# The last layer's routed experts fed by indirect transfers through device memory, and one clipped cross attention a unit deeper

## What was changed

The order becomes: routing, first half of the shared expert, routed experts, second half of the shared expert. Routing now yields for each token its two rows in a table of 8 x 320 rows (`idx`; an index beyond the table where the expert was full) and the two weights (`wsel`), and zeroes the table in device memory. During the first half GpSimd writes each token's row to its places with 32 indirect transfers of 128 rows. The routed stage loads the 320 rows of an expert with plain transfers, transposes them on TensorE, runs the expert, and stores its output rows. During the second half GpSimd fetches the rows back with 32 indirect transfers, and VectorE adds them, weighted, after the four token tiles of a unit. In `cross_heads` with clip the transposes stand four units behind the scores in place of three, and `ex` has six buffers in place of four; the other caller keeps its numbers, with one copy of the output moved by one step. The routed stage before is removed; of the one that takes its place only the new lines are shown.

```diff
+        self.rows_in = nc.dram_tensor("rows_in", (E * CAPACITY, D), F32, kind="Internal").ap()
+        self.rows_out = nc.dram_tensor("rows_out", (E * CAPACITY, D), F32, kind="Internal").ap()
...
+                if empty is not None:
+
+                    sp.wait_ge(s["zero"], 1)
+                    flat_rows = empty.rearrange("(p a) d -> p (a d)", p=P)
+                    W = flat_rows.shape[1]
+                    parts = range(0, W, 8 * D)
+                    for o in parts:
+                        sp.dma_start(flat_rows[:, o:min(o + 8 * D, W)], zero[:, 0:min(8 * D, W - o)]).then_inc(s["emptied"], 16)
+                    sp.wait_ge(s["emptied"], 16 * len(parts))
...
-                dve.tensor_scalar(slot[:, :, 0:E], before[:], -NO_SLOT, None, ALU.add)
-                dve.tensor_scalar(before[:], before[:], float(CAPACITY), None, ALU.is_lt)
-                dve.memset(slot[:, :, E:E + 2], NO_SLOT)
-                dve.drain()
-                dve.tensor_tensor(wgt[:, :, 0:E], tmp[:], before[:], ALU.mult)
-                dve.tensor_tensor(before[:], before[:], cum[:], ALU.mult)
-                dve.drain()
-                dve.tensor_tensor(slot[:, :, 0:E], slot[:, :, 0:E], before[:], ALU.mult)
-                dve.drain()
-                dve.tensor_scalar(slot[:, :, 0:E], slot[:, :, 0:E], NO_SLOT, None, ALU.add)
+                dve.tensor_scalar(cum[:], before[:], float(CAPACITY), None, ALU.is_lt)
+                dve.tensor_tensor(L[:], before[:], base[:].rearrange("p (a e) -> p a e", a=1).broadcast_to(flat), ALU.add)
+                dve.drain()
+                dve.tensor_tensor(wgt[:, :, 0:E], tmp[:], cum[:], ALU.mult)
+                dve.tensor_scalar(cum[:], cum[:], -1.0, -float(2 * E * CAPACITY), ALU.add, ALU.mult)
+                dve.drain()
+                dve.tensor_tensor(L[:], L[:], cum[:], ALU.add)
+                dve.drain()
+                for i in range(2):
+                    for src, dst in ((L[:], at), (wgt[:, :, 0:E], wsel)):
+                        dve.tensor_tensor(tmp[:], sel[:, i], src, ALU.mult)
+                        dve.drain()
+                        dve.tensor_reduce(dst[:, :, i], tmp[:], AX.X, ALU.add)
+                        dve.drain()
+                dve.tensor_copy(idx[:], at[:])
...
+            if beside is not None:
+                @block.gpsimd
+                def _(pool):
+                    beside(pool, sent)
...
+                        if more is not None:
+                            more(dve, n, sent)
...
+def dispatched_experts(c, name, rows_in, rows_out, got, inner, w_gate, w_up, w_down):
...
+        xr = st.sb("xr", [P, 2, SC, D])
+        xg = st.sb("xg", [P, 2, KC, C])
+        hT = st.sb("hT", [P, 2, MI, C])
         gated = st.sb("gated", [P, 2, C])
         w1 = st.sb("w1", [P, 2, 2, KC, inner])
         w2 = st.sb("w2", [P, 2, MI, D])
+        er = st.sb("er", [P, 2, SC, D])
         ps = st.ps("ps", [P, 8, 512])
+        names = ("w_in0", "w_in1", "x_in0", "x_in1", "turned", "xg", "up", "sil", "h", "down", "er", "stored0", "stored1")
+        s = {n: st.sem(n) for n in names}
+        PIECES = 1 + (C % P > 0)
+
+        def pieces(rows, tile, e, j):
+
+            first = rows[e * C:e * C + FULL * P, :].rearrange("(k p) d -> p k d", p=P)
+            pairs = [(tile[:, j, 0:FULL, :], first)]
+            if C % P:
+                pairs.append((tile[0:CW[-1], j, FULL, :], rows[e * C + FULL * P:(e + 1) * C, :]))
+            return pairs
+
         with nc.Block() as block:
             @block.sync
             def _(sp):
+                for e in range(E + 1):
                     j = e % 2
+                    if e < E:
+                        if e >= 2:
+                            sp.wait_ge(s["xg"], e - 1)
+                        load_weights(sp, pieces(rows_in, xr, e, j), s[f"x_in{j}"])
+                        if e >= 2:
+                            sp.wait_ge(s["down"], e - 1)
+                        load_weights(sp, [(w1[:, j, 0], w_gate[e].rearrange("(k p) m -> p k m", p=P)),
+                                          (w1[:, j, 1], w_up[e].rearrange("(k p) m -> p k m", p=P)),
+                                          (w2[:, j], w_down[e].rearrange("(k p) m -> p k m", p=P))], s[f"w_in{j}"])
+                    if e >= 1:
+                        sp.wait_ge(s["er"], e)
+                        for sb, row in pieces(rows_out, er, e - 1, 1 - j):
+                            sp.dma_start(row, sb).then_inc(s[f"stored{1 - j}"], 16)
                 for j in range(2):
+                    sp.wait_ge(s[f"stored{j}"], E // 2 * 16 * PIECES)
 
             @block.gpsimd
             def _(pool):
+                pool.memset(got[:], 0.0)
 
             @block.tensor
             def _(pe):
+                def turn(e):
+                    j = e % 2
+                    pe.wait_ge(s[f"x_in{j}"], (e // 2 + 1) * 16 * PIECES)
+                    if e >= 1:
+                        pe.wait_ge(s["xg"], e)
+                    for q in range(SC):
+                        for k in range(KC):
+                            last = pe.transpose(ps[:, k, q * P:q * P + CW[q]], xr[0:CW[q], j, q, k * P:(k + 1) * P], c.ident[0:CW[q], 0:CW[q]])
+                    last.then_inc(s["turned"], 1)
+
+                def up(e):
+                    j = e % 2
+                    pe.wait_ge(s[f"w_in{j}"], (e // 2 + 1) * 48)
+                    pe.wait_ge(s["xg"], e + 1)
+                    for m in range(MI):
+                        if e * MI + m >= 2:
+                            pe.wait_ge(s["h"], e * MI + m - 1)
+                        for g in range(2):
                             for k in range(KC):
+                                last = pe.matmul(ps[:, 2 + 2 * (m % 2) + g, 0:C], w1[:, j, g, k, m * P:(m + 1) * P], xg[:, j, k, :],
+                                                 start=(k == 0), stop=(k == KC - 1))
+                        last.then_inc(s["up"], 1)
+
+                def down(e):
+                    j = e % 2
+                    if e >= 1:
+                        pe.wait_ge(s["er"], e)
+                    pe.wait_ge(s["h"], (e + 1) * MI)
+                    for q in range(SC):
                         for m in range(MI):
+                            last = pe.matmul(ps[0:CW[q], 6 + q // 2, (q % 2) * D:(q % 2 + 1) * D], hT[:, j, m, q * P:q * P + CW[q]],
+                                             w2[:, j, m, :], start=(m == 0), stop=(m == MI - 1))
+                    last.then_inc(s["down"], 1)
+
+
+                turn(0)
+                up(0)
+                for e in range(1, E + 1):
+                    if e < E:
+                        turn(e)
+                        up(e)
+                    down(e - 1)
 
             @block.scalar
             def _(act):
+                def bring(e):
+                    act.wait_ge(s["turned"], e + 1)
+                    if e >= 2:
+                        act.wait_ge(s["h"], (e - 1) * MI)
+                    act.activation(xg[:, e % 2], ps[:, 0:KC, 0:C], ACT.Copy).then_inc(s["xg"], 1)
+
+                bring(0)
+                for e in range(E):
+                    for m in range(MI):
+                        q = e * MI + m
+                        act.wait_ge(s["up"], q + 1)
+                        if q >= 2:
+                            act.wait_ge(s["h"], q - 1)
+                        act.activation(gated[:, m % 2, :], ps[:, 2 + 2 * (m % 2), 0:C], ACT.Silu).then_inc(s["sil"], 1)
+                    if e + 1 < E:
+                        bring(e + 1)
 
             @block.vector
             def _(dve):
+                def store(e):
+                    j = e % 2
+                    dve.wait_ge(s["down"], e + 1)
+                    if e >= 2:
+                        dve.wait_ge(s[f"stored{j}"], e // 2 * 16 * PIECES)
+                    last = dve.tensor_copy(er[:, j, 0:SC // 2 * 2, :], ps[:, 6:6 + SC // 2, :].rearrange("p a (k d) -> p (a k) d", d=D))
+                    if SC % 2:
+                        last = dve.tensor_copy(er[0:CW[-1], j, SC - 1, :], ps[0:CW[-1], 6 + SC // 2, 0:D])
+                    dve.drain()
+                    dve.sem_inc(s["er"], 1)
+
+                for e in range(E + 1):
+                    if e < E:
                         for m in range(MI):
+                            dve.wait_ge(s["sil"], e * MI + m + 1)
+                            if e >= 2 and m == 0:
+                                dve.wait_ge(s["down"], e - 1)
+                            dve.tensor_tensor(hT[:, e % 2, m, :], gated[:, m % 2, :], ps[:, 3 + 2 * (m % 2), 0:C], ALU.mult).then_inc(s["h"], 1)
+                    if e >= 1:
+                        store(e - 1)
+
+
+def send_rows(pool, rows, idx, feat, sent):
+
+    for t in range(NT):
+        for j in range(2):
+            pool.indirect_dma_start(out=rows[:, :], out_offset=bass.IndirectOffsetOnAxis(ap=idx[:, t, j:j + 1], axis=0),
```

(195 more changed lines are left out.)

57 lines of the change are left out of this document (7 added, 50 removed).

## The program it belongs to

```python
def _L3_ffn_ref(x, router_w, rg, ru, rd, sg, su, sd):
    ...
    capacity = max(int(CAP_FACTOR * T / E), 1)
    xf = x.reshape(T, h)
    eps = jnp.finfo(x.dtype).eps
    xn = xf * jax.lax.rsqrt(jnp.mean(xf * xf, axis=-1, keepdims=True) + eps)
    logits = xn @ router_w.T
    probs = jax.nn.softmax(logits, axis=-1)
    topk_p, topk_i = jax.lax.top_k(probs, K)
    rw = topk_p / jnp.sum(topk_p, axis=-1, keepdims=True)
    one_hot = jax.nn.one_hot(topk_i, E, dtype=x.dtype)
    mask = one_hot.sum(1)
    wdense = (one_hot * rw[..., None]).sum(1)
    sel = mask.T.astype(bool)
    order = jnp.argsort(~sel, axis=1, stable=True)
    dispatch = order[:, :capacity]
    count = sel.sum(axis=1)
    valid = (jnp.arange(capacity)[None, :] < count[:, None]).astype(x.dtype)
    xg = xf[dispatch]
    gate = jax.nn.silu(jnp.einsum('ech,ehi->eci', xg, rg))
    up = jnp.einsum('ech,ehi->eci', xg, ru)
    eout = jnp.einsum('eci,eih->ech', gate * up, rd)
    w = jnp.take_along_axis(wdense.T, dispatch, axis=1)
    contrib = eout * (w * valid)[..., None]
    routed = jnp.zeros_like(xf).at[dispatch.reshape(-1)].add(contrib.reshape(-1, h))
    shared = jax.nn.silu(x @ sg) * (x @ su) @ sd
    return shared + SCALE * routed.reshape(b, s, h)
```

## Where the time went without the edit

| what | value |
|---|---|
| median of three runs | 7454.11 us (7443.41 to 7458.25) |
| profiled execution, its own time | 7451.6 us |
| profiled execution, span | 7449.9 us |
| mean granted TensorE clock | 0.901 |
| busy share of the span: PE, PEld, DVE, ACT, POOL | 78%, 47%, 51%, 30%, 12% |
| moved by DMA | 92.21 MB, HBM read 86.90 MB |

### Its profile

How to read it: one execution, slowest core, us unless ns; L and a number is a source line. 1 busy time by engine, 2 the same in 40 slices (tenths; PEclk the granted TensorE clock), 3 DMA queues, 4 the chain that set the end, 5 groups by cost and what they waited for, 6 DMA issues and landing times. The chain is left out here.

```text
span 7449.9 us, 78547 instructions
## 1 busy us (share of the span) xinstructions
PE 5811.9 (78%) x27070; PEld 3473.5 (47%) x27070; DVE 3830.3 (51%) x6276; ACT 2200.5 (30%) x3183; POOL 928.3 (12%) x658
## 2 busy tenths in 40 slices
PE   6777777799775278558877888788777877797998
PEld 3333322366454133235566666666643333454665
DVE  5566568411335739744555555555545554413343
ACT  3444478311431310022222222222134443210000
POOL 2011000000101114342211111111010101100000
PEclk9999989899996689878989999999999998898998
DMA  0000000000000000000000000000000000100100
GB/s 32 6 6 6 1 5 1 17 17 11 19 7 11 15 27 0 5 6 31 0 10 5 4 4 5 4 4 5 12 12 4 4 4 7 36 0 35 51 34 28
DMA packets 63736, 92.21 MB, mean 12 GB/s; under 512 B 11368, under 2 KB 48752, under 8 KB 62968
## 3 DMA queue, kind: packets, MB, share of 16 engines
q1 hardware_dynamic: 63480, 89.01, 3.6%
HBM read 86.90 MB, written 2.10 MB: 12 GB/s over the span
## 5 line engine op out<-in xcount | busy, mean ns | idle before, releaser
L656 DVE TENSOR_REDUCE l3x_s_negmax<-l3x_s_ps 128x1 f32<-128x1024 f32 x256 | 304.4, 1220 | 130.4 <-PE l3x_s_ps L461 130.2
L1062 PE MATMUL l0x_rho<-l0x_z,l0x_sel 128*77 128x512 f32 x616 | 301.8, 613 | 75.9 <-DVE l0x_z L1026 66.5
L656 DVE TENSOR_REDUCE l0a_negmax<-l0a_ps 128x1 f32<-128x1024 f32 x256 | 304.4, 1220 | 90.8 <-PE l0a_ps L461 89.5
L997 ACT ACTIVATE l0x_h<-l0x_feT,l0x_txb 128x1024 f32 x308 | 328.9, 1138 | 22.6 <-DVE l0x_z L1026 22.6
L626 ACT ACTIVATE l3x_s_pt<-l3x_s_ps 128x1024 f32<-128x1024 f32 x256 | 247.2, 1023 | 130.6 <-PE l3x_s_ps L521 130.1
L2695 PE MATMUL l3a_p_ps<-l3a_wsb,xT 128*128 128x512 f32 x512 | 242.4, 638 | 49.4 <-issue 41.0
L461 PE MATMUL l0a_ps<-l0a_part,l0a_qm 128*128 128x512 bf16 x512 | 171.3, 419 | 129.5 <-DVE l0a_negmax L656 76.7
L1354 DVE SCALAR_TENSOR_TENSOR x_res<-l0f_e_ps,l0f_wgt,x_res 128x256 f32<-128x256 f32 x128 | 61.9, 484 | 389.0 <-PE l0f_e_ps L1314 389.0
L461 PE MATMUL l3x_s_ps<-l3x_s_part,l3x_s_qm 128*128 128x512 bf16 x512 | 168.0, 412 | 114.2 <-DVE l3x_s_negmax L656 62.5
L1302 PE MATMUL l0f_e_ps<-xT,l0f_e_w 128*128 128x512 f32 x512 | 227.2, 598 | 10.1 <-DMA l0f_e_b<-in_l0f_b 10.1
L1302 PE MATMUL l3f_s_ps<-xT,l3f_s_w 128*128 128x512 f32 x512 | 223.4, 598 | 13.7 <-DMA l3f_s_w<-in_l3f_sd 13.7
(11 more groups left out here) (806 smaller groups left out, 12628.8 us busy)
## 6 DMA issues: line engine op xcount, KB each, us to landing
l0f_e_w<-in_l0f_W SPq DMA_DIRECT2D x16, 512.0 KB, 4.2
l3f_e_w<-in_l3f_g SPq DMA_DIRECT2D x8, 1024.0 KB, 5.0
l3f_e_w<-in_l3f_u SPq DMA_DIRECT2D x8, 1024.0 KB, 7.2
l3f_e_w<-in_l3f_d SPq DMA_DIRECT2D x8, 1024.0 KB, 9.6
l3a_wsb<-in_l3a_w SPq DMA_DIRECT2D x9, 512.0 KB, 3.4
l0a_w<-in_l0a_wqk SPq DMA_DIRECT2D x8, 512.0 KB, 3.2
x_res<-in_x SPq DMA_DIRECT2D x1, 2048.0 KB, 8.2
l1a_qkw_cs<-in_l1a_cs SPq DMA_DIRECT2D x2, 1024.0 KB, 7.2
```

Source lines behind the costliest of these rows:

```text
L656: dve.tensor_reduce(negmax[:, m // HC, m % HC, :], ps[:, bank:bank + 2, :], AX.XY, ALU.max, negate=True).then_inc(s["mx_done"], 1)
L997: last = act.activation(h[:, t % 2, k, :], feT[:, k, bass.ds(bi * S, S)], ACT.Tanh, bias=txb[:, k, bass.ds(bi * S2 + t, 1)])
L1062: last = pe.matmul(rho[0:S2, hf, :], sel[:, S2 - 1 - t:2 * S2 - 1 - t], z[:, t % 2, hf * 512:(hf + 1) * 512], start=(t == 0), stop=(t == S ...
```

## Forecast, written ahead of the run

TensorE was taken to bound the last stage. From 7454 us, 260 us gained in the routed stage and 30 us given back made 7224 us, range 7150 to 7285; faster 0.95, the same 0.01, slower 0.04.

## Timing with the edit

Faster: a run takes 2.7% less time than it did.

The changed kernel takes 7240.35 us (median of four runs, 7231.55 to 7241.67) where the kernel before takes 7448.76 us (median of four; the 7454.11 us given above is the median of three of them). The ratio is 0.9731, 95% interval 0.9719 to 0.9743: faster, by 208 us.

A forecast was written before the change was run, and what follows sets the result against it.

The forecast's parts named there:

- The new wait of TensorE on weights: Routed stage: weights requested only after the down product two experts earlier and its store; 14 us for six experts, 84 us.
- The 226 us of matmuls that stay: Routed stage: the experts' own arithmetic on TensorE stays on the path, 139.9 us up and 86.2 us down.
- The routed stage in place of 595 us: Last layer's routed experts: about 335 us in place of 595 us, 260 us gained, by dropping one-hot gathering, spreading and scattering.
- Given back: Costs of 30 us: shared expert's second half about 18, adding fetched rows 4 plus as much in stalls, routing 4.
- The indirect transfers hide: Shared expert's halves: 32 transfers fit in a half of 168 us, 5.2 us each, at an expected 2 to 4 us.
- the forecast's strongest way to end slower: Each indirect transfer holds GpSimd 9.5 us; 64 against 335 us of cover add 273 us, about 7497 us; slower 0.04.
- Clip's cross attention: Clipped cross attention's loop: 0 us, within a few; the copy stands behind the newest unit's exponential on ScalarE whatever the depth.

## Looking back

### Why the prediction was right

The forecast was 7224 us, 230 us below the kernel before; it was 7240 us, 208 us below. The main cause is shown: TensorE no longer gathers and scatters. In the routed stage its busy time fell from 546.6 to 248.3 us, because 321.6 us of one-hot matmuls are gone, 11.4 us of transposes came, and the matmuls that stay took 12 us longer; the stage fell from 583.9 to 350.2 us. VectorE's comparisons and splits went as well (243.6 to 39.3 us busy), but TensorE had stood still for only 37.3 of the 583.9 us, so TensorE's waits for them can't have been worth more than that. A kernel that sent and fetched the rows with nothing beside the transfers, and the shared expert uncut as before, was still 1.7% (126 us; ratio 0.9831, interval 0.9813 to 0.9849) faster than the kernel before. So the gain does not hang on the cover that the halves of the shared expert give to the transfers; that cover is worth another 70 us.

That the sum came within 16 us is in part luck: the routed stage gave 26 us less than forecast, while 7.5 us less were given back and the kernel before was 5 us faster in its median of four than the 7454 us that the sum began with.

Point by point:

- **The new wait of TensorE on weights, because they are asked for only after an earlier down product and its store; forecast at 14 us for each of six experts, 84 us.** The mechanism was right, the size 8 us too low. From the end of a down product to the start of the next up product it was 14.8 to 16.1 us, 92 us for the six. The rows, which the forecast had only beside the weights, were waited for first: 38.4 us of the stage's standing still ended on them and 58.4 us on the weights, the opening of the stage included. With an expert's rows and its gate and up weights asked for one expert (29.7 us) earlier, and the down weights waited for only by the down product, the gap was 1.8 us and the kernel 98 us faster, though these transfers landed no faster (8.9 us for the up weights after 8.1 us): the wait was due to the time of the request.
- **The 226 us of matmuls that stay, taken as they were.** Too small by 12 us. The up matmuls took 152.7 us for 139.9, and the traces put it on TensorE's clock. The one up product that began 0.84 us after the transposes took 17.47 us, at a granted clock of 1.00; the seven before which TensorE stood still for 7.6 to 9.1 us took 18.9 to 20.1 us. In one of these the granted clock was 0.50 in the first 2.7 us (6862.70 to 6865.40) and 0.99 in the rest (6865.53 to 6881.40): the two levels, 1.2 and 2.4 GHz. The longest of these matmuls took 903 ns, the median 432 ns. With the waits gone the granted clock of the stage was 0.97 in place of 0.85, and the up matmuls took 142.5 us. A wait costs the slow matmuls behind it too.
- **The routed stage in place of 595 us, forecast at 335 us, a gain of 260 us.** 350.2 us in place of 583.9 us, a gain of 233.7 us. The 595 us came from windows on round numbers, which began 12.8 us before the stage's first request, in the routing, and ended 1.7 us before its end; the 335 us left out the clock and put the wait 8 us too low, and the opening, the last store and the barrier were a few us cheaper than taken. This term is the furthest off.
- **Given back: 18 us for cutting the shared expert, 8 us for the additions, 4 us for routing.** 22.9 us for the first two together: the shared expert takes 183.18 + 186.15 = 369.33 us in two halves and took 346.47 us in one piece (6464.37 to 6810.84, its first weight request to the next stage's first instruction). Routing did not grow: 28.9 us, 29.3 us in the kernel before. So 22.5 us in place of 30 us.
- **The indirect transfers hide, at 2 to 4 us each against 5.2 us of cover.** They hide, at 1.28 to 1.30 us each; the 32 are issued in the first 42 us of a half of 183 us or more. The 2 to 4 us were a guess, and so were the 9.5 us for which each might hold GpSimd, the forecast's strongest way to end slower: GpSimd was busy for about 1.0 us with each.
- **Clip's cross attention: nothing, within a few us.** The loop did stay at 11.1 us for two units. The stage still ended 5.0 us sooner from its first clip to its last copy (179.3 to 174.3 us; 175.1 and 174.8 us in two further kernels with the same cross attention). Most of it is there by the eighth unit, whose clip comes 32.7 us after the first before and 28.7 us after. That the first units run further ahead because the first transpose comes later is argued from this; no run undid this part alone.

The sum closes on the traces: the last layer falls from 1001.5 us (6448.4 to 7449.9) to 789.4 us (6450.5 to 7239.9), 212.1 us, which is the 233.7 us less 22.9 us, with about 1 us from routing and normalizing. The 5 us of the cross attention are all but undone by stages that the change leaves alone: the clipped cross attention's first projection began 5.9 us later in the changed kernel's trace, and the last layer began at 6450.5, 6442.7 and 6448.4 us in the changed kernel and two further kernels whose code is the same up to there. So a few us between two spans are no effect.

### What to carry to other kernels

Where a one-hot matmul only moves rows, price the move as transfers: 128 rows of 1 KB cost GpSimd 1.3 us here, and 32 of them fit into a quarter of a stage that runs anyway. When a stage's TensorE work shrinks, ask again when each of its loads is requested: the weight loads that hid behind gather and scatter stood in the open once these were gone, and asking for an expert's rows and its gate and up weights one expert earlier, in the buffers that were there, gave 98 us for a few lines. Cut a window at the stage's first request, not at a round number, before taking its length as the thing to be saved.

### What the runs showed of the hardware

Indirect transfers issued one behind the other overlap: GpSimd starts the next after 1.28 to 1.30 us while each takes 2.3 to 2.6 us to land. Beside running matmuls and with TensorE idle their pace was the same, but for a few fetches in stages of their own that stood up to 1.39 us apart. In those stages the 32 took 42 us from the first issue to the last landing when sent (6896.28 + 2.3 - 6856.41) and 42.9 us to the start of the last additions when fetched (7254.62 to 7297.52).

The two transfers of the store, two row loads and three weight loads of an expert, issued together by SyncE, took 3.7 us only to issue (6848.51 to 6852.24). The last, the down weights, landed 11.1 us after its issue (median), where it took 9.6 us in the kernel before, behind the gate and up weights alone, and 6.0 us where it was asked for ahead of the store, the rows and the other weights. That the row transfers make up the 1.5 us between the first two is not shown: the last of the three weight loads that open the halves of the shared expert took 11.8 and 11.6 us with no row load ahead of it.
